# A two-input feature network on one core: the order of TensorE's last products and their widths

### What is the reference?

```python
# wfts, bfts: (1024, 5120) f32; stm: (1024, 1); ft_w: (4, 5120); l1_w: (8, 8); l2_w: (1, 8)
w = einsum('bf,of->bo', wfts, ft_w) + ft_b
b = einsum('bf,of->bo', bfts, ft_w) + ft_b
acc = stm * concatenate([w, b], 1) + (1.0 - stm) * concatenate([b, w], 1)
l1_x = clip(acc, 0, 1)
l2_x = clip(einsum('bi,oi->bo', l1_x, l1_w) + l1_b, 0, 1)
y = einsum('bi,oi->bo', l2_x, l2_w) + l2_b      # (1024, 1)
```

### What does the change do?

Of unit 3's second half, blocks 48 to 79 are multiplied in four parts of 8 blocks; each waits until 1, 3, 4 and 5 pieces of unit 4 are turned. `AHEAD_B`, the blocks of unit 3 that are multiplied for six tiles before the other two have come, goes from 24 to 16. `SPREAD` covers blocks 30 to 79 of tiles 0 to 3 alone, 10 blocks a step. Blocks 0 to 29 of unit 4 are multiplied once for all eight tiles (256 columns a call), when range 0 of tiles 4 to 7 has been turned. `FIRST_DONE` is this wide step, so it is step 5 in place of 4, and the small products of the first half come before ranges 2, 3 and 4 in place of 1, 2 and 3. Those small products are one call over 128 columns in place of four over 32. The sum over `wfts` for the second half's layer 1, and the bias of the first half, are computed ahead of unit 4's steps. Loads, turns and their order stay.

```diff
--- before.py
+++ after.py
@@ -34,16 +34,20 @@
 FIRST_PIECES = 2 * HALF_T - 1
 
 
-SPREAD = ((0, 20), (20, 20), (40, 20), (60, 10), (70, 10))
+
+FIRST_BLOCKS = RANGES[0][1]
+KEPT = ((1, 48, 8), (3, 56, 8), (4, 64, 8), (5, 72, 8))
+SPREAD = ((30, 10), (40, 10), (50, 10), (60, 10), (70, 10))
 STEPS = (*((FIRST_PIECES - 1 + i, first, blocks, 0, HALF_T) for i, (first, blocks) in enumerate(SPREAD)),
-         *((FIRST_PIECES + (i + 1) * HALF_T, first, blocks, HALF_T, HALF_T)
-           for i, (first, blocks) in enumerate(RANGES)))
-
-FIRST_DONE = len(SPREAD) - 1
+         (FIRST_PIECES + HALF_T, 0, FIRST_BLOCKS, 0, TILES),
+         *((FIRST_PIECES + (i + 2) * HALF_T, first, blocks, HALF_T, HALF_T)
+           for i, (first, blocks) in enumerate(RANGES[1:])))
+
+FIRST_DONE = len(SPREAD)
 X1_FIRST, X2_FIRST, Y_FIRST = range(FIRST_DONE + 2, FIRST_DONE + 5)
 
 
-AHEAD_B, AHEAD_T = 24, 6
+AHEAD_B, AHEAD_T = 16, 6
 
 W_SPLIT = 8
 W_BLOCKS = BLOCKS // W_SPLIT
@@ -116,12 +120,13 @@
         mixed = [sb(f"mixed{s}", [P, N]) for s in range(SIDES)]
         w_sums = sb("w_sums", [P, N])
         b_sums = sb("b_sums", [P, N // 2])
-        x1_raw = sb("x1_raw", [P, GN])
-        x2_raw = sb("x2_raw", [P, GN])
-        y_raw = sb("y_raw", [PAIRS, GN])
-        x1 = [sb(f"x1_{h}", [P, GN]) for h in range(2)]
-        x2 = [sb(f"x2_{h}", [P, GN]) for h in range(2)]
-        y_out = [sb(f"y_out{h}", [PAIRS, GN]) for h in range(2)]
+
+        x1_raw = sb("x1_raw", [Q, N // 2])
+        x2_raw = sb("x2_raw", [Q, N // 2])
+        y_raw = sb("y_raw", [NQ, N // 2])
+        x1 = [sb("x1_0", [Q, N // 2]), sb("x1_1", [P, GN])]
+        x2 = [sb("x2_0", [Q, N // 2]), sb("x2_1", [P, GN])]
+        y_out = [sb("y_out0", [NQ, N // 2]), sb("y_out1", [PAIRS, GN])]
 
         acc = [ps(f"acc{s}", [P, 512]) for s in range(SIDES)]
         p_cols = ps("p_cols", [P, 512])
@@ -183,6 +188,8 @@
 
         halves = out.rearrange("(h b r) o -> h b (r o)", h=2, r=Q)
 
+        first_out = out.rearrange("(h t q r) o -> h q t (r o)", h=2, q=NQ, r=Q)[0]
+
         rows = [x[:].rearrange("p (t h) f -> p t (h f)", h=2) for x in raw]
         eye = small[:, S_EYE:S_EYE + Q]
 
@@ -235,7 +242,7 @@
             nc.gpsimd.tensor_scalar(x2[0][:], x2_raw[:], 0.0, 1.0, ALU.max, ALU.min).then_inc(x2_first_ready, 1)
             pool.wait_ge(cols_ready, 1)
             pool.wait_ge(y_first_copied, 1)
-            nc.gpsimd.tensor_scalar(y_out[0][:], y_raw[:], cols[0:PAIRS, C_L2B:C_L2B + 1], None,
+            nc.gpsimd.tensor_scalar(y_out[0][:], y_raw[:], cols[0:NQ, C_L2B:C_L2B + 1], None,
                                     ALU.add).then_inc(y_first_ready, 1)
 
         @block.scalar
@@ -258,13 +265,13 @@
             act.wait_ge(first_summed, 1)
             nc.scalar.copy(b_sums[:], acc[1][:, 0:N // 2]).then_inc(first_copied, 1)
             act.wait_ge(x1_first_sum, 1)
-            nc.scalar.copy(x1_raw[:], p_x1[0][:, 0:GN]).then_inc(x1_first_copied, 1)
+            nc.scalar.copy(x1_raw[:], p_x1[0][0:Q, 0:N // 2]).then_inc(x1_first_copied, 1)
             act.wait_ge(x2_first_sum, 1)
-            nc.scalar.copy(x2_raw[:], p_x2[0][:, 0:GN]).then_inc(x2_first_copied, 1)
+            nc.scalar.copy(x2_raw[:], p_x2[0][0:Q, 0:N // 2]).then_inc(x2_first_copied, 1)
             act.wait_ge(y_first_sum, 1)
-            nc.scalar.copy(y_raw[:], p_y[0][0:PAIRS, 0:GN]).then_inc(y_first_copied, 1)
+            nc.scalar.copy(y_raw[:], p_y[0][0:NQ, 0:N // 2]).then_inc(y_first_copied, 1)
             act.wait_ge(y_first_ready, 1)
-            act.dma_start(halves[0], y_out[0][:]).then_inc(first_stored, 16)
+            act.dma_start(first_out, y_out[0][:].rearrange("q (t r) -> q t r", r=Q)).then_inc(first_stored, 16)
 
         @block.vector
         def _(dve):
@@ -350,11 +357,12 @@
                 nc.tensor.matmul(acc[side][:, 0:N], ftb_all[:].rearrange("k a m -> k (a m)"), part_row[:],
                                  start=True, stop=False)
 
-            def add_l1_bias(h):
-                nc.tensor.matmul(p_x2[h][:, 0:GN], l1b_all[:].rearrange("k a m -> k (a m)"), one_row[:, 0:GN],
-                                 start=True, stop=False)
-
-            add_l1_bias(1)
+            def add_l1_bias_first():
+                nc.tensor.matmul(p_x2[0][0:Q, 0:N // 2], l1b_all[:, 0:NQ].rearrange("k a m -> k (a m)"),
+                                 one_row[:, 0:N // 2], start=True, stop=False)
+
+            nc.tensor.matmul(p_x2[1][:, 0:GN], l1b_all[:].rearrange("k a m -> k (a m)"), one_row[:, 0:GN],
+                             start=True, stop=False)
 
             def multiply_rows(group, half):
                 for b in range(half * HALF_B, (half + 1) * HALF_B):
@@ -376,6 +384,35 @@
                         start=False, stop=last and b >= first + blocks - NQ, skip_group_check=after)
                 return done
 
+
+            def add_groups_first(side):
+                return nc.tensor.matmul(p_x1[0][0:Q, 0:N // 2], cols[:, C_SEL:C_SEL + Q], mixed[side][:, 0:N // 2],
+                                        start=side == 0, stop=side == 1)
+
+            def layer1_first():
+                return nc.tensor.matmul(p_x2[0][0:Q, 0:N // 2], l1_diag[0:Q, 0:NQ].rearrange("p q h -> p (q h)"),
+                                        x1[0][:], start=False, stop=True)
+
+            def layer2_first():
+                return nc.tensor.matmul(p_y[0][0:NQ, 0:N // 2], l2_diag[0:Q, 0:NQ], x2[0][:], start=True, stop=True)
+
+
+            def add_groups(side):
+                for g in range(GROUPS):
+                    t = HALF_T + g
+                    last = nc.tensor.matmul(p_x1[1][g * Q:(g + 1) * Q, 0:GN], cols[:, C_SEL:C_SEL + Q],
+                                            mixed[side][:, t * Q:(t + 1) * Q], start=side == 0, stop=side == 1)
+                return last
+
+            def layer1():
+                for g in range(GROUPS):
+                    part = slice(g * Q, (g + 1) * Q)
+                    last = nc.tensor.matmul(
+                        p_x2[1][part, 0:GN],
+                        l1_diag[part, g * NQ:(g + 1) * NQ].rearrange("p q h -> p (q h)"), x1[1][part, :],
+                        start=False, stop=True)
+                return last
+
             pe.wait_ge(w_ready, 2 * NQ)
             for group in range(2):
                 pe.wait_ge(rows_turned, (group + 1) * TILES - 1)
@@ -389,46 +426,30 @@
             multiply(0, AHEAD_B, HALF_B // 2 - AHEAD_B)
             multiply(0, 0, AHEAD_B, AHEAD_T, TILES - AHEAD_T)
             pe.wait_ge(tiles_turned, TILES + 1)
-            multiply(0, HALF_B // 2, HALF_B // 2).then_inc(unit_done, 1)
-
-
-            def add_groups(h, side, start=False, stop=False):
-                for g in range(GROUPS):
-                    t = h * HALF_T + g
-                    last = nc.tensor.matmul(p_x1[h][g * Q:(g + 1) * Q, 0:GN], cols[:, C_SEL:C_SEL + Q],
-                                            mixed[side][:, t * Q:(t + 1) * Q], start=start, stop=stop)
-                return last
-
-            def layer1(h):
-                for g in range(GROUPS):
-                    part = slice(g * Q, (g + 1) * Q)
-                    last = nc.tensor.matmul(
-                        p_x2[h][part, 0:GN],
-                        l1_diag[part, g * NQ:(g + 1) * NQ].rearrange("p q h -> p (q h)"), x1[h][part, :],
-                        start=False, stop=True)
-                return last
-
-            def layer2(h):
-                return nc.tensor.matmul(p_y[h][0:PAIRS, 0:GN], l2_diag[:], x2[h][:], start=True, stop=True)
+            multiply(0, HALF_B // 2, KEPT[0][1] - HALF_B // 2)
+            for pieces, first, blocks in KEPT:
+                pe.wait_ge(tail_turned, pieces)
+                multiply(0, first, blocks)
+
+
+            pe.wait_ge(cols_ready, 1)
+            pe.wait_ge(w_mixed, 1)
+            add_groups(0)
+            pe.wait_ge(l1_ready, 1)
+            add_l1_bias_first()
 
             for i, (pieces, *part) in enumerate(STEPS):
                 if i == X1_FIRST:
-                    pe.wait_ge(w_mixed, 1)
                     pe.wait_ge(first_mixed, 1)
-                    pe.wait_ge(cols_ready, 1)
-                    pe.wait_ge(mix_ready, 2)
-                    add_groups(0, 0, start=True)
-                    add_groups(0, 1, stop=True).then_inc(x1_first_sum, 1)
-                    add_groups(1, 0, start=True)
-                    pe.wait_ge(l1_ready, 1)
-                    add_l1_bias(0)
+                    add_groups_first(0)
+                    add_groups_first(1).then_inc(x1_first_sum, 1)
                 if i == X2_FIRST:
                     pe.wait_ge(x1_first_ready, 1)
-                    layer1(0).then_inc(x2_first_sum, 1)
+                    layer1_first().then_inc(x2_first_sum, 1)
                 if i == Y_FIRST:
                     pe.wait_ge(l2_ready, 1)
                     pe.wait_ge(x2_first_ready, 1)
-                    layer2(0).then_inc(y_first_sum, 1)
```

(7 more changed lines are left out.)

### Where does the old version spend its time?

How to read it: one execution, slowest core, us unless ns; L and a number is a source line. 1 busy time by engine, 2 the same in 40 slices (tenths; PEclk the granted TensorE clock), 3 DMA queues, 4 the chain that set the end, 5 groups by cost and what they waited for, 6 DMA issues and landing times.

```text
span 109.9 us, 2652 instructions
## 1 busy us (share of the span) xinstructions
PE 52.0 (47%) x1236; PEld 43.7 (40%) x1236; DVE 93.9 (85%) x65; ACT 13.8 (13%) x18; POOL 7.2 (7%) x12
## 2 busy tenths in 40 slices
PE   0087000000069967000029995502989705998771
PEld 0085000000069956000029994401646305988550
DVE  0269949899898957989899999999999999999941
ACT  4269993000000000000000000100000000001000
POOL 8900000000000000000000000020000000001020
PEclk9999999999999999755555599975599985589999
DMA  4999999999999999999999999999999999999500
GB/s 66 382 417 473 417 425 455 388 462 425 417 455 388 461 425 410 453 388 421 425 429 425 412 425 408 425 435 417 412 412 412 412 412 402 396 398 381 192 1 1
DMA packets 6458, 42.20 MB, mean 384 GB/s; under 512 B 784, under 2 KB 2320, under 8 KB 4144
## 3 DMA queue, kind: packets, MB, share of 16 engines
q1 hardware_dynamic: 6368, 41.95, 92.5%
q10 hardware_dynamic: 80, 0.10, 0.4%
HBM read 42.04 MB, written 0.00 MB: 383 GB/s over the span
## 4 chain that ended last, share of the span: by engine, by line
DMA 55%; PE 24%; DVE 12%; SPq 3%; issue 3%; ACT 0%
DMA raw<-wfts 45%; PE acc L372 11%; PE acc L362 11%; DMA raw<-bfts 10%; DVE raw L299 9%; SPq L205 3%; DVE raw L308 3%; SPq L203 1%; PE p_x L398 0%; PE p_l1w L354 0%; PE p_x L405 0%; DVE mixed L322 0%; ACT b_sums L259 0%; PE p_y L412 0%; DVE y_out L330 0%
## 5 line engine op out<-in xcount | busy, mean ns | idle before, releaser
L308 DVE STREAM_TRANSPOSE raw<-raw 128x2560 f32<-128x2560 f32 x16 | 44.6, 2824 | 6.1 <-DMA raw<-wfts 6.1
L299 DVE STREAM_TRANSPOSE raw<-raw 128x2560 f32<-128x2560 f32 (+6 forms) x36 | 45.2, 1325 | 0.2 <-DMA raw<-bfts 0.2
L362 PE MATMUL acc<-raw,w_diag 128*32 128x128 f32 x640 | 23.0, 314 | 37.5 <-DVE raw L308 34.8
L362 PEld LDWEIGHTS acc<-raw,w_diag 128*32 128x32 f32 x640 | 21.7, 129 | 38.7 <-issue 24.2
L372 PE MATMUL acc<-raw,w_diag 128*32 128x128 f32 (+3 forms) x528 | 23.3, 339 | 11.5 <-DVE raw L299 10.3
L372 PEld LDWEIGHTS acc<-raw,w_diag 128*32 128x32 f32 x528 | 17.1, 127 | 17.1 <-DVE raw L299 11.5
L254 ACT COPY w_diag<-w_cols 32x640 f32<-32x640 f32 x8 | 10.4, 1344 | 1.1 <-DVE w_cols L277 1.1
L257 ACT COPY w_sums<-acc 128x256 f32<-128x256 f32 x1 | 0.4, 372 | 53.4 <-PE acc L362 53.4
L228 POOL TENSOR_TENSOR mixed<-w_sums,mix 128x256 f32<-128x256 f32 x1 | 0.7, 728 | 65.7 <-ACT w_sums L257 65.7
L272 DVE COPY to_all<-small 32x128 f32<-32x128 f32 x1 | 0.7, 710 | 4.9 <-DMA small<-params 4.9
L224 POOL MEMSET w_diag<- 128x5120 f32 x1 | 4.4, 4354 | 0.0
(11 more groups left out here) (46 smaller groups left out, 14.6 us busy)
## 6 DMA issues: line engine op xcount, KB each, us to landing
raw<-wfts SPq DMA_DIRECT2D x7, 2560.0 KB, 30.9
raw<-bfts SPq DMA_DIRECT2D x9, 1280.0 KB, 20.8
raw<-bfts SPq DMA_DIRECT2D x6, 640.0 KB, 15.1
raw<-wfts SPq DMA_DIRECT2D x2, 1280.0 KB, 7.5
raw<-bfts SPq DMA_DIRECT2D x4, 480.0 KB, 17.4
raw<-bfts SPq DMA_DIRECT2D x4, 320.0 KB, 15.0
raw<-bfts SPq DMA_DIRECT2D x4, 240.0 KB, 12.2
raw<-bfts SPq DMA_DIRECT2D x4, 160.0 KB, 9.3
```

The costliest lines, as they stand in the source:

```text
L299: return nc.vector.transpose(part, part)
L308: nc.vector.transpose(part, part).then_inc(rows_turned, 1)
L362: done = nc.tensor.matmul(acc[0][j * Q:(j + 1) * Q, group * HALF_T * Q:(group + 1) * HALF_T * Q], w_diag[:, b].rearrange("p q s o -> p (q ...
```

### How long did it take before?

| | before |
|---|---|
| time, median of 3 runs | 111.39 us (111.25 to 111.46) |
| profiled execution: its own time | 111.68 us |
| profiled execution: span | 109.9 us |
| mean granted TensorE clock | 0.86 |
| TensorE busy | 52.0 us (47%) |
| VectorE busy | 93.9 us (85%) |
| ScalarE, GpSimd busy | 13.8 us, 7.2 us |
| HBM read | 42.04 MB, 383 GB/s over the span |

### What was expected?

VectorE's turns and TensorE's backlog were taken to set the end; 0.3 us won by the wide step, with about 7.3 us of work and waits after, put sums near 105.75, hence 111.1 us, 8 in 10 between 110.7 and 111.7.

### Did it help?

Run time went up by 0.78%.

| | before | after |
|---|---|---|
| median of 6 runs each, same chip | 111.56 us (111.25 to 111.73) | 112.39 us (112.21 to 112.64) |
| ratio | | 1.0078, 95% interval 1.0059 to 1.0098 |
| profiled execution: its own time, span | 111.68, 109.9 us | 112.44, 110.7 us |
| last turn of VectorE ends (start + us) | 105.10 | 105.12 |
| mixing of the last sums starts | 106.06 | 106.83 |

What follows compares the result with a forecast made beforehand.

Steps and rivals of the forecast that it cites:

- Two engines set the end; loads and turns stay; at most 0.6 us can be won.: End of kernel: TensorE finishes 0.96 us after VectorE's last turn; range 4 needs about 0.3 us, leaving about 0.6 us.
- The kept-back blocks fill TensorE's idle time, and 50 calls keep pace even at half clock.: TensorE before the wide step: 32 kept-back blocks fill 4.46 us idle; 50 calls replace 80 and keep pace with turns.
- The wide step takes 3.3 us and ends at 100.7.: TensorE from 97.4: 30 calls of 256 columns take 3.3 us, ending at 100.7 against 101.0 before, winning 0.3 us.
- The small products shrink by roughly as much as the copy's wait moves in, and about 7.3 us of work remain until the end.: After the wide step: the copy's 0.4 us is offset by smaller products; total about 7.3 us of work and waits.
- the backlog: TensorE's work left over after VectorE's last turn, finishing 0.96 us later; said to begin at 91.82, waking at clock 0.50.
- Sums complete near 105.75.: End of TensorE's block sums, before VectorE's mixing: forecast near 105.75, 0.3 us earlier, of 0.6 us possible.
- the "issue" gap of 0.76 us: TensorE time lost to "issue" before the change, 0.76 us; forecast to add to the total where it still falls in the way.
- The strongest way to end slower: the clock is still low in the wide step, 111.9 us.: Scattered parts leave TensorE's clock at 0.50; wide step ends near 101.8, giving 111.9 us; chance of slower overall 0.21.

Runs made afterwards that it cites:

- the two repaired runs: Kernel after the change, with either the first half's layer 2 multiplied after range 4, or its small layers in their old form; each 111.41 us (1.0003, 1.0000).

### Why was the prediction wrong?

The prediction forecast 111.1 us, 0.3 us faster; the kernel took 112.39 us against 111.56 us before, a ratio of 1.0078 (1.0059 to 1.0098).

**The main cause.** The last sums wait for the first half's small layers. The wide step completes the first half's sums only at 101.2 us of the span, in place of 98.9. From there run three small products with ScalarE's copies and GpSimd's clamps between them, and the last product stands in TensorE's order ahead of the last range of blocks. Its tiles now are 32x128 in place of 128x32, so that a clamp takes 0.63 us in place of 0.32. TensorE reaches that product with nothing else to do, waits 0.36 us for the second clamp, spends 0.37 us on the product, and starts the last range at 106.16, though its last piece was turned at 105.12. Three runs show it. With that one product put behind the last range the kernel took 111.41 us (ratio to before 1.0003, 0.9992 to 1.0013). With the old 128x32 form at the new places it also took 111.41 us (1.0000, 0.9986 to 1.0014). With the two clamps left out it took 111.58 us (1.0019, 1.0007 to 1.0030). The late place and the slow form are both needed: the new form at the old, earlier places took 111.58 us (1.0015, 0.9999 to 1.0031).

Step by step:

- *Two engines set the end; loads and turns stay; at most 0.6 us can be won.* The first two parts held: the last turn ends at 105.12 us against 105.10, and from the mixing to the end it is 3.9 us against 3.8. The bound of 0.6 us was too large. It gave the 10 records of range 4 a share of a row of 58, about 0.3 us; in a row of its own range 4 took 0.62 us in the kernel after. A row's time does not fall in step with its records: rows of 40, 20 and 10 records took 1.30, 0.85 and 0.62 us there. The least idle time before the mixing in any profile is 0.71 us, so against 0.96 us about 0.25 us (an estimate) could be won, less than the 0.3 us that was forecast.
- *The kept-back blocks fill TensorE's idle time, and 50 calls keep pace even at half clock.* Held. The wide step starts at 97.51, as forecast, and with nothing kept back at 97.24. The kept-back parts had no share in the outcome: without them the kernel took 112.29 us (1.0088, 1.0073 to 1.0103).
- *The wide step takes 3.3 us and ends at 100.7.* Too low: it took 3.68 us and ended at 101.19. Its 60 records took 3.65 us, and 58 records of half the columns took 1.83 us before, so a wide call costs as much as two narrow ones. The estimate took the rate of a longer row, 15,872 columns in 6.92 us or 0.44 ns a column; the wide step's 7,680 columns took 0.48 ns each. Why is not shown. So nothing was won by this point: before, range 0 of the second half was done at 101.0.
- *The small products shrink by roughly as much as the copy's wait moves in, and about 7.3 us of work remain until the end.* This is the step that failed. It added up TensorE's busy time and took the small layers for filling between ranges, as they had been. The stretch from 97.51 to the mixing took 9.3 us. Of the 2.0 us above the sum, 0.4 us are the wide step's and 0.55 us the two waits for clamps (0.19 and 0.36 us), which the sum did not have; the rest lies in the short rows of the ranges and in the small products. These did not shrink but grew, from 0.78 to 0.99 us in the chain of waits: what stands ahead of layer 1 went from 0.56 to 0.21 us, but layers 1 and 2 went from 0.22 to 0.78 us. Between them stand 0.26 us of copy and 0.63 us of clamp, each once per layer. Before, TensorE never waited for them, as it had turned ranges left to multiply meanwhile (the backlog); the change took away what had hidden them.
- *Sums complete near 105.75.* This does not follow from the prediction's own sum. The 7.3 us from 97.4 on end at 104.7, before the last turn (105.10), and with the "issue" gap of 0.76 us at 105.5. The 105.75 us is the old start of the mixing less 0.3 us. No "issue" gap fell into this stretch after the change.
- *The strongest way to end slower: the clock is still low in the wide step, 111.9 us.* This was not the way it went. The granted clock was 0.50 from 90 to 92, but 1.00 from 94 on, through the wide step and all that followed. Slower came by another road.

Where did the expected gain go? The backlog itself did go: in the two repaired runs VectorE idles 0.71 and 0.72 us before the mixing against 0.96 in the profiled execution of the kernel before. But that execution took 111.68 us, above the median of its kernel. The medians of the repaired runs (111.41 us) equal that of the kernel before on the same chip (111.39 us). So even without the new wait the 0.3 us were not there to be had: the work of range 4 (0.62 us) stands behind the last turn in all these kernels.

On GpSimd's clamp, the page "GPSIMD Engine Reference" of the Trainium skill, section 1 (Specifications), states that each of its 8 cores owns 16 partitions. By that a tile of 32 partitions keeps two cores at work with four times the elements each. The trace agrees in direction: 0.32 us for 128x32 and 0.63 us for 32x128, so 96 more elements a partition cost 0.32 us.

### What carries over to other kernels?

When a step that completes a partial result moves later, follow the dependent chain behind it through every engine, with copies and clamps, and compare its end with the place where its last product stands in the issue order; adding up the busy time of the main engine misses it. Before a gain is forecast, take the time of the last piece from a short row of its own size, not as a share of a long row: here the share gave 0.3 us, the short row 0.62 us, and almost nothing was left to win. A backlog on the main engine hides such a chain, so removing the backlog can put the chain on the critical path. A small layer that nobody awaits soon belongs behind the last urgent work in the issue order, and its tile should keep many partitions and few columns where GpSimd handles it.

### What did the runs show of the hardware?

- GpSimd's clamp of the same 4,096 numbers took 0.315 us as 128x32 and 0.634 us as 32x128; an add took 0.37 us as 16x32 and 0.60 us as 4x128. In these rows the columns set the time and not the partitions. ScalarE's copy out of PSUM went from 0.19 to 0.25 us.
- One more cause of lost time turned up in TensorE's own issue. The kernel before, with only the 32 blocks kept back, ran at the full granted clock from 88 to 104 us with narrow calls, 144 records in 4.98 us. It stood idle for 1.10 and 1.75 us with nothing but "issue" on record, then saw the clock fall to 0.57 on average from 104 to 106, and took 112.11 to 113.78 us, against a median of 111.39 us for the kernel before. With the wide step beside the kept-back blocks no gap of this kind appeared after 76 us.
- These gaps have fixed places. Counted over the program, each one in all eight profiles (0.26 to 2.50 us) comes right after matrix-product record 222, 478, 606, 990 or 1117. The distances are 256, 128, 384 and 127 records, whatever tile is being worked on, and each such record has one weight load beside it (1,236 of each in the kernel before). The profile's queue of the kind "instruction" moved 9 packets, 0.15 MB, in that kernel; with only the blocks kept back, such packets of 16 KB began at 95.10 and 101.31 us, 1.5 and 0.8 us ahead of the two gaps. The pace mattered too: that run went through the records up to its two gaps in 4.5 us (from 92.10) and 4.4 us (from 97.72), while the kernel after took 6.1 us (93.14 to 99.28) for the same count as the first of them and had no gap. This points to the fetching of instructions. No run changed it, so the cause is not shown by experiment.
- On such gaps the page "Runtime: NRT & Kernel Launch" of the Trainium skill, section "Instruction fetch mechanics", says that each engine fetches its instructions in blocks of 16 KiB (256 instructions) by a DMA queue of its own, mostly hidden. The trace agrees in the count, as 128 products and 128 weight loads make 256. At 4.4 us a block the fetch was not hidden here, if the gaps are fetches.
